# Gathered blocks of a graph layer: plain gathers and a direct adding DMA in place of adding gathers

**Trace summary.** One profiled execution on the slowest core, in us unless ns is written; L12 is line 12 of the kernel. 1 busy time (PEld: TensorE's weight loads), 2 busy tenths in 40 slices (PEclk: granted clock), 3 DMA queues, 4 the chain that ended last, 5 costly groups with the idle time before them and its releaser, 6 DMA issues.

```text
span 1242.8 us, 19853 instructions
## 1 busy us (share of the span) xinstructions
PE 979.7 (79%) x6771; PEld 826.3 (66%) x6772; DVE 831.3 (67%) x1710; ACT 509.1 (41%) x998; POOL 746.4 (60%) x526
## 2 busy tenths in 40 slices
PE   8889963965946928919929749569398999999997
PEld 7777842854835827817727537458277999999996
DVE  7878843944936818809729549368266787788876
ACT  6774421422423414404304324224137566555661
POOL 3331888888888888888888888888820111111111
PEclk9999985996977978969959969879789999999999
DMA  7199554555555454555545545554543111111110
GB/s 252 56 243 159 82 87 68 89 84 79 87 77 86 80 81 82 81 81 90 81 72 91 85 73 88 82 82 80 76 142 119 40 42 48 51 42 46 38 42 30
DMA packets 100719, 105.54 MB, mean 85 GB/s; under 512 B 10404, under 2 KB 96830, under 8 KB 100638
## 3 DMA queue, kind: packets, MB, share of 16 engines
q0 software_dynamic: 63360, 68.90, 35.0%
q1 hardware_dynamic: 37278, 35.58, 9.1%
HBM read 78.78 MB, written 25.67 MB: 84 GB/s over the span
## 4 chain that ended last, share of the span: by engine, by line
PE 61%; issue 20%; DVE 9%; POOL 5%; DMA 3%; ACT 2%; DVEq 0%; ACTq 0%; SPq 0%; POOLq 0%
PE banks L1968 28%; PE banks L2077 10%; PE banks L1944 7%; PE banks L2091 7%; POOL partial L807 5%; PE banks L2096 4%; PE banks L1809 3%; DMA h_rows<-tab 2%; DVE hot_src L982 2%; DVE hot_key L982 2%; PE banks L1980 1%; PE banks L1915 1%; ACT gf L1739 1%; ACT gh L1737 1%; PE banks L1799 0%
## 5 line engine op out<-in xcount | busy, mean ns | idle before, releaser
L807 POOL DMA_INDIRECT partial<-h_rows,node_row x360 | 617.7, 1716 | 132.6 <-issue 109.4
L1968 PE MATMUL banks<-tab,adj 128*128 128x512 f32 x1960 | 498.8, 405 | 1.3 <-ACT adj L1680 1.3
L1675 ACT CAST adj<-banks 128x784 fp32r<-128x784 f32 x312 | 239.1, 817 | 563.9 <-PE banks L1944 561.4
L1968 PEld LDWEIGHTS banks<-tab,adj 128*128 128x128 f32 x1960 | 364.2, 192 | 74.2 <-DVE tab L1095 1.5
L982 DVE TENSOR_TENSOR hot_src<-iota_src,turned 128x2048 bf16<-128x2048 bf16 x160 | 194.8, 1218 | 34.1 <-PE banks L1944 33.5
L1980 PE MATMUL banks<-extra_row,hot_extra 128*128 128x256 f32 x18 | 10.7, 699 | 235.4 <-issue 202.5
L1236 DVE TENSOR_TENSOR partial<-partial 128x512 f32<-128x512 f32 x9 | 6.2, 692 | 252.4 <-DMA partial<-h_rows,node_row 252.4
L1980 PEld LDWEIGHTS banks<-extra_row,hot_extra 128*128 128x128 f32 x18 | 4.5, 310 | 238.9 <-issue 238.9
L1944 PEld LDWEIGHTS banks<-hot_key,hot_src 128*128 128x128 bf16 x2496 | 126.6, 101 | 46.5 <-issue 32.6
L982 DVE TENSOR_TENSOR hot_key<-iota_key,turned 128x1568 bf16<-128x1568 bf16 x160 | 154.8, 968 | 0.0
L1944 PE MATMUL banks<-hot_key,hot_src 128*128 128x98 bf16 x2496 | 150.0, 213 | 3.8 <-DVE hot_key L982 3.1
(11 more groups left out here) (258 smaller groups left out, 1168.5 us busy)
## 6 DMA issues: line engine op xcount, KB each, us to landing
xin<-in_x SPq DMA_DIRECT2D x49, 128.0 KB
x_dram<-x SPq DMA_DIRECT2D x49, 128.0 KB
x1f<-x_dram POOLq DMA_DIRECT2D x16, 384.0 KB, 3.7
out<-res SPq DMA_DIRECT2D x48, 128.0 KB, 1.7
partial<-h_rows,node_row POOLq DMA_INDIRECT x360
h_rows<-tab SPq DMA_DIRECT2D x5, 1024.0 KB, 12.9
h_rows<-tab POOLq DMA_DIRECT2D x5, 1024.0 KB, 16.4
W1a<-in_W POOLq DMA_DIRECT2D x8, 512.0 KB, 6.1
```

The source lines that it names most:

```text
L807: g.indirect_dma_start(out=partial[:, u, a, :], out_offset=None, in_=h_rows, in_offset=bass.IndirectOffsetOnAxis(ap=node_row[:, u, k:k + 1 ...
L1675: s.copy(adj[k][:, :].rearrange("p (q n) -> p q n", n=P)[:, :, at:at + 2 * BANK_NODES].rearrange("p q (b n) -> p q b n", b=2), bank_pairs[ ...
L1968: last = mm(acc[k][:, :], adj[k][:, q * P:(q + 1) * P], tab[:, q, :], start=(at == 0), stop=(at == T - 1), skip_group_check=True)
```

**Old kernel.**

| What | Value |
|---|---|
| median of three runs | 1246.22 us (1243.05 to 1249.0) |
| profiled execution, its time and its span | 1244.34 us, 1242.8 us |
| busy share of the span: TensorE, VectorE, ScalarE, GpSimd | 79%, 67%, 41%, 60% |
| first and last start of an adding gather (L807) | 121.3 us, 899.1 us |
| VectorE idle ahead of L1236 until the gathers landed | 252.4 us in 9 waits |
| adding DMA of a table part to `h_rows`, 1024 KB, issue to landing (median) | 16.4 us |
| DMA engines' mean busy share in most slices of the stage | 0.5 |

**Reference program.**

```python
h = layernorm(x) @ W
out = segment_sum(h[src] * (dinv[src] * dinv[dst])[:, None], dst, num_segments=N) + b
x = x + where(out > 0, out, prelu_a * out)
```

**Change tried.** The gathers no longer add. A block now has 40 rows per node: its own row (loaded as before) and 39 fetched ones, in ten groups of four. The first group lands in the four partial sums themselves; each later group lands in one of three buffers of four rows (`fetched`), and one direct DMA from SBUF to SBUF adds the whole buffer to the partial sums. That DMA is issued after the next group's gathers, waits for its four gathers and for the add before it; a buffer is used again once its add has landed. The partial sums need no clearing. Gathered blocks are every sixth block from block 8 on, seven in all, with 42 dense blocks instead of 40, and the rounds of one are spread over five dense windows.

```diff
-SUMMED = 40
-GFIRST, GCYCLE = 5, 5
-PARTIALS = 5
+SUMMED = 39
+GFIRST, GCYCLE = 8, 6
+WIDE = 4
+GROUPS = (SUMMED + 1) // WIDE
+FETCHED = 3
...
-                def add_round(m, k):
...
-                    if m or k >= PARTIALS:
-                        pool.wait_ge(partial_in[a], landings(m, k) - 16)
+                def fetch_round(m, r):
+
+                    k, group = m % 2, r // WIDE
+                    if r == 1:
+                        pool.wait_ge(node_row_made, m + 1)
+                        if m >= 2:
+                            pool.wait_ge(epi, GATHERED[m - 2] * EPI + (2 * EPI + 2))
+                    if group == 0:
+                        into, landed = partial[:, k, r, :], partial_in[k]
+                    else:
+                        n = group_number(m, group)
+                        into, landed = fetched[:, n % FETCHED, r % WIDE, :], fetched_in[n % FETCHED]
+                        if r % WIDE == 0 and n >= FETCHED:
+                            pool.wait_ge(group_added, (n - FETCHED + 1) * 16)
                     g.indirect_dma_start(
-                        out=partial[:, u, a, :], out_offset=None, in_=h_rows,
-                        in_offset=bass.IndirectOffsetOnAxis(ap=node_row[:, u, k:k + 1], axis=0),
-                        bounds_check=last_row, compute_op=ALU.add).then_inc(partial_in[a], 16)
+                        out=into, out_offset=None, in_=h_rows,
+                        in_offset=bass.IndirectOffsetOnAxis(ap=node_row[:, k, r - 1:r], axis=0),
+                        bounds_check=last_row).then_inc(landed, 16)
+
+                def add_group(m, group):
+
+                    k, n = m % 2, group_number(m, group)
+                    pool.wait_ge(fetched_in[n % FETCHED], (n // FETCHED + 1) * 16 * WIDE)
+                    if group == 1:
+                        pool.wait_ge(own_in[k], m // 2 * 16 + 16)
+                        pool.wait_ge(partial_in[k], (m // 2 + 1) * 16 * (WIDE - 1))
+                    if n:
+                        pool.wait_ge(group_added, n * 16)
+                    g.dma_start(partial[:, k, :, :], fetched[:, n % FETCHED, :, :], accum_op=ALU.add).then_inc(group_added, 16)
...
-                    for m, k in rounds(i):
-                        add_round(m, k)
-                        if k == SUMMED - 1:
+                    for m, r in rounds(i):
+                        fetch_round(m, r)
+                        if r % WIDE == WIDE - 1:
+                            if r // WIDE > 1:
+                                add_group(m, r // WIDE - 1)
+                            elif r // WIDE == 0 and m:
+                                add_group(m - 1, GROUPS - 1)
+                        if r == SUMMED:
                             load_extra_rows(m)
+                add_group(NGATH - 1, GROUPS - 1)
...
                 def add_partials(m):
-                    for a in range(PARTIALS):
-                        dve.wait_ge(partial_in[a], block_landings(m, a))
+                    dve.wait_ge(group_added, group_number(m + 1, 1) * 16)
...
-                def clear_partials(m):
```

More of the change, by code:

```diff
@@ L139, in rounds, with group_number @@
         m, j = divmod(i, SLOTS_PER)
[L140 to L147, removed]
+        n = GROUPS * WIDE
+        return [(m, r) for r in range(max(1, n * j // SLOTS_PER), n * (j + 1) // SLOTS_PER)] if m < NGATH else []
+    def group_number(m, group):
+        return m * (GROUPS - 1) + group - 1
+    assert SUMMED + 1 == GROUPS * WIDE
     assert T % 4 == 1 and T == NG * GT + 1 and NG % 2 == 0
@@ L178, in gnn_ffn_kernel @@
         eps = sb("eps", [P, 1])
-        no_sum = sb("no_sum", [P, 1])
         neg_half = sb("neg_half", [P, 1])
@@ L284, in gnn_ffn_kernel @@
         xmv = room("xmv", [P, T, 2])
-        partial = room("partial", [P, 2, PARTIALS, D])
+        before_extra = room("before_extra", [P, NGATH, P], BF16)
+        room = tenants(ROOM_AT, ADJ_AT)
+        partial = room("partial", [P, 2, WIDE, D])
+        fetched = room("fetched", [P, FETCHED, WIDE, D])
         node_src = room("node_src", [P, 2, SUMMED], I32)
@@ L289, in gnn_ffn_kernel @@
         hot_extra = room("hot_extra", [P, 2, P])
-        before_extra = room("before_extra", [P, NGATH, P], BF16)
         has_edge = room("has_edge", [P, SUMMED])
@@ L427, in gnn_ffn_kernel @@
         node_row_made = sem("node_row_made")
-        partial_clear = sem("partial_clear")
         own_in = [sem(f"own_in{k}") for k in range(2)]
-        partial_in = [sem(f"partial_in{a}") for a in range(PARTIALS)]
+        partial_in = [sem(f"partial_in{k}") for k in range(2)]
+        fetched_in = [sem(f"fetched_in{u}") for u in range(FETCHED)]
+        group_added = sem("group_added")
         partials_added = sem("partials_added")
@@ L504, in gnn_ffn_kernel @@
         res_free = sem("res_free")
-        N_FIRST = 7
+        N_FIRST = 6
         NODE_AT, EXTRA_AT = P, 2 * P
@@ L691, in _ @@
             pool.sem_inc(prep, 2 * PREP)
-            for buf, value in ((ident[:, :], 0.0), (eps[:, :], LN_EPS), (no_sum[:, :], 0.0), (one_few[:, 0, :], 1.0), (ones[:, :], 1.0), (W[:, :, 0:1], -1.0 / (D * ROOT))):
+            for buf, value in ((ident[:, :], 0.0), (eps[:, :], LN_EPS), (one_few[:, 0, :], 1.0), (ones[:, :], 1.0), (W[:, :, 0:1], -1.0 / (D * ROOT))):
                 g.memset(buf, value).then_inc(first_consts, 1)
@@ L796, in add_low_rows @@
                                 accum_op=ALU.add).then_inc(h_summed, 16)
-                def add_round(m, k):
-                    u, a = m % 2, k % PARTIALS
-                    if k == 0:
+                def fetch_round(m, r):
+                    k, group = m % 2, r // WIDE
+                    if r == 1:
                         pool.wait_ge(node_row_made, m + 1)
-                        pool.wait_ge(own_in[u], m // 2 * 16 + 16)
-                        pool.wait_ge(partial_clear, m + 1)
-                    if m or k >= PARTIALS:
-                        pool.wait_ge(partial_in[a], landings(m, k) - 16)
-                    g.indirect_dma_start(
-                        out=partial[:, u, a, :], out_offset=None, in_=h_rows,
-                        in_offset=bass.IndirectOffsetOnAxis(ap=node_row[:, u, k:k + 1], axis=0),
-                        bounds_check=last_row, compute_op=ALU.add).then_inc(partial_in[a], 16)
+                        if m >= 2:
[7 more added lines that the diff above has]
+                            pool.wait_ge(group_added, (n - FETCHED + 1) * 16)
+                    g.indirect_dma_start(
+                        out=into, out_offset=None, in_=h_rows,
+                        in_offset=bass.IndirectOffsetOnAxis(ap=node_row[:, k, r - 1:r], axis=0),
+                        bounds_check=last_row).then_inc(landed, 16)
@@ L1233, in add_partials @@
                     k = m % 2
-                    for a in range(PARTIALS):
-                        dve.wait_ge(partial_in[a], block_landings(m, a))
+                    dve.wait_ge(group_added, group_number(m + 1, 1) * 16)
                     v.tensor_tensor(partial[:, k, 0:2, :], partial[:, k, 0:2, :], partial[:, k, 2:4, :], ALU.add).then_inc(partials_added, 1)
                     dve.wait_ge(extra_summed, m + 1)
-                    v.tensor_tensor(partial[:, k, 4, :], partial[:, k, 4, :], extra_ps, ALU.add).then_inc(partials_added, 1)
-                    dve.wait_ge(partials_added, m * 3 + 2)
-                    v.tensor_tensor(partial[:, k, 1, :], partial[:, k, 1, :], partial[:, k, 4, :], ALU.add).then_inc(partials_added, 1)
+                    dve.wait_ge(partials_added, m * 2 + 1)
+                    v.tensor_tensor(partial[:, k, 1, :], partial[:, k, 1, :], extra_ps, ALU.add).then_inc(partials_added, 1)
                 def partial_sum(m):
-                    dve.wait_ge(partials_added, m * 3 + 3)
+                    dve.wait_ge(partials_added, m * 2 + 2)
                     x1_sum(GATHERED[m], partial[:, m % 2, 0:2, :].rearrange("p a d -> p (a d)"), 0)
@@ L1702, in counts @@
                             deviation(d - 1)
-                        if s_ == 2 and beside and GATHERED.index(d - 1) + 2 < NGATH:
-                            clear_partials(GATHERED.index(d - 1) + 2)
                 keep_edges(0)
@@ L1708, in _ @@
                 keep_first(BANKS - 1)
-                for m in range(2):
-                    clear_partials(m)
                 for b in range(1, ND):
@@ L1978, in sum_extra @@
                     if m:
-                        pe.wait_ge(partials_added, m * 3 - 1)
+                        pe.wait_ge(partials_added, m * 2)
                     mm(extra_ps, hot_extra[:, m % 2, :], extra_row[:, m % 2, :], start=True, stop=True, skip_group_check=True).then_inc(extra_summed, 1)
```

**Forecast.** GpSimd was taken to bound the stage before, nearly balanced with TensorE after. Stalls -229 us, restarts -28 and two dense windows +29 gave 1018 us; about 20 us for a late last block made 1038 us, range 1012 to 1105.

**Outcome.** The kernel now needs 18.2% less time.

The kernel after takes 1018.41 us (median of four runs, 1017.19 to 1021.56) against 1245.23 us before on the same chip: ratio 0.818, 95% interval 0.8151 to 0.8208. That is 226.8 us less.

What follows compares the result with a forecast made beforehand.

Steps and rivals of the forecast that it cites:

- GpSimd as the limit of the stage: In the stage of dense and gathered blocks, GpSimd, not TensorE, sets the pace: 87 us per gathered block.
- The way from there to TensorE's standstill: VectorE waits in order at the sum of partials, so next one-hot tiles and TensorE wait: 25.4 us per cycle.
- The price of a plain gather: On GpSimd, a plain gather of 128 rows was to cost 1.05 to 1.25 us instead of 1.72 us.
- A block was forecast at 75 to 83 us: GpSimd's time per gathered block: 39 gathers at 1.35 to 1.55 us, nine adding DMAs, some 11 us of other fetches.
- An adding DMA: GpSimd's cost for each of nine direct adds per block, estimated at about 1.3 us including a gap.
- The other fetches: GpSimd's remaining fetches per gathered block, besides gathers and adds, put at some 11 us.
- the 0.37 us of the prediction: Time between GpSimd's adding gathers in the kernel before, taken as some 0.37 us.
- The gain: Nine stalls go (-229 us), their slow restarts go (-28), two more dense windows come (+29), giving 1018 us.
- slow restarts: After each of nine TensorE standstills, about 3 us of slow restart was to go, 28 us in all.
- The 20 us added: About 20 us on top of 1018 us, for the last gathered block coming a little late at 79 us a block.
- The way to slower: Chained adds of 16.4 us each: 63 take 1033 us, kernel ends near 1500 us; chance of slower 0.04.

**Why the prediction was right, and where steps missed.**

The main cause: in the kernel before, GpSimd paced the whole stage. Its gathers followed each other with pauses of 0.30 us, and two engines waited for them: VectorE at the sum of a block, 252.4 us in nine waits, and TensorE ahead of the small matmul for the nodes with more neighbours, 235.4 us in nine. The change cut GpSimd's work from nine blocks of 86.4 us to seven of 76.3 us, and TensorE's own time became the limit. Each half alone leaves GpSimd the pace: with seven blocks but adding gathers the kernel took 1115.3 us (131 us gained), with plain gathers and direct adds but nine blocks 1130.2 us (116 us gained). The two gains add up to 248 us; 227 us were had together, since at that point TensorE takes over. Taking the adding away altogether, with seven blocks and the sums of these blocks left out, gave 1019.2 us, no gain over the 1018.4 us of the kernel after.

One standstill of the kernel before (start, duration, what, idle time ahead of it):

```profile
466.61 1.04 POOL L782 DMA_INDIRECT extra_row<-h_rows,extra_src  x1 [0.30 <-issue]
...
468.55 0.69 DVE L1236 TENSOR_TENSOR partial<-partial 128x512 f32<-128x512 f32 x1 [27.29 <-DMA partial<-h_rows,node_row]
...
469.57 1.19 PE L1980 MATMUL banks<-extra_row,hot_extra 128*128 128x256 f32 x2 [25.51 <-issue]
...
471.60 1.22 DVE L982 TENSOR_TENSOR hot_src<-iota_src,turned 128x2048 bf16<-128x2048 bf16 x1
```

Right behind a block's last gather GpSimd fetches the rows of the nodes with more neighbours (L782). These fetches land 2.8 to 2.9 us after their start, here at about 469.5 us, and TensorE's small matmul on the rows (L1980) starts then. So TensorE and VectorE wait side by side for the same stretch of GpSimd's program. How long either would have stood without the other's wait was not tried.

Point by point:

- GpSimd as the limit of the stage: right, by these runs.
- The way from there to TensorE's standstill, by the one-hot tiles that VectorE makes only after its wait: this step missed. The standstills of the kernel before ended at the small matmul, with the landing of rows that GpSimd fetched; in the one shown that was 2 us before VectorE began a new tile. With seven blocks and adding gathers the way did run over VectorE: it waited 120.1 us for edges, and TensorE for its tiles.
- The price of a plain gather, 1.05 to 1.25 us for 128 rows, from a single plain fetch of 1.04 us: right, at the upper end, 1.25 us. With the adding alone taken out of the old gathers, and the sums so left out, they fell from 1.72 to 1.22 us and the kernel to 1056.4 us, so it is the adding that cost.
- A block was forecast at 75 to 83 us and took 76.3 us, partly by luck: two terms were too large. An adding DMA, put at about 1.3 us with a pause, costs 1.01 us and follows the last gather without a pause: nine take 9.3 us, not 11.7. The other fetches, put at 11 us, take the remaining 6.4 us. The 39 gathers with their pauses take 60.6 us, about the upper bound of their forecast. The pause between gathers in the kernel before was 0.30 us; the 0.37 us of the prediction contain one wait of 23.2 us ahead of the first gather.
- The gain, 229 us of standstills and 28 us of slow restarts less 29 us for two more windows: the sum, 1018 us, is the measured time to within a microsecond, which is luck in part. The standstills come to 235.4 us, as the first takes 32.9 us and not 25.4, and TensorE's other idle time grew by 4 us: its idle time, the span less its busy time, fell from 263.1 to 31.4 us. A cycle of five windows takes 75.1 us, not 73.5 us. No run separated the restarts. An estimate: two windows of 14.65 us more should have added 29.3 us to TensorE's busy time, which grew by 4.6 us, so some 25 us went with the restarts.
- The 20 us added because "the last gathered block, at 79 us a block, still comes a little late": this step failed. The last block was ready at about 659 us and VectorE came at 664.9 us. GpSimd took 76.3 us a block, not 79, while the five windows beside it took 75.1 us; so it lost hardly anything of the lead that it had. It did come late with edges of the dense blocks: VectorE waited 28.1 us for them in eight waits. With seven blocks and no adding at all GpSimd was done 53 us sooner still, these waits fell to 1.2 us and the time stayed the same, so the lateness cost nothing that can be measured. That left the forecast 20 us too high, at 1038 us, with the measured time inside its range.
- The way to slower, a chain of adds of 16.4 us each: it did not occur. An add of 512 KB landed in 4.7 to 5.9 us where the chain of waits shows it, one was issued every 8.3 us on average, and GpSimd waited about 7 us for landings in all. The 16.4 us had been measured on adds twice as large into DRAM, with other adds and stores of the same table in flight.

The clock followed the standstills. The kernel before, three stretches of one cycle: inside a standstill, just after it, and the rest (length, busy us of TensorE, its weight loads, VectorE, ScalarE and GpSimd, granted clock, DMA share, GB/s):

```profile
446.00:469.00 23.00, 0.00 (x0) 0.00 (x0) 0.45 (x1) 0.00 (x0) 19.04 (x14) 0.54 0.50 76
469.50:477.00 7.50, 7.42 (x45) 5.98 (x45) 5.94 (x12) 1.81 (x4) 6.30 (x4) 0.63 0.40 55
477.00:531.00 54.00, 54.00 (x418) 43.66 (x415) 47.34 (x84) 25.66 (x41) 46.07 (x27) 1.00 0.53 90
```

TensorE did nothing for 23 us, and the granted clock there is near its lower level of 1.2 GHz; its mean is still low (0.63) over the first 7.5 us of new work, and full afterwards. Over the execution the clock rose from 0.898 to 0.995, as fits the missing standstills. Its part of the gain is the smaller one: nine times 7.5 us at 0.63 instead of 1.00 is some 25 us of 227, an estimate from this one cycle that agrees with the one above.

**What to carry to other kernels.**

When one engine paces a stage, count its work as pieces times price, and set beside it the time of the engine that would take over: the gain ends where they meet, and two measures that are each worth over 100 us then give less than their sum. Here an adding indirect DMA cost 0.49 us more of GpSimd's time than a plain one; four plain gathers and one direct add for them cost less, where there is room for buffers. After such a change look again at which product of the busy engine is awaited, and by whom: two engines can wait for it side by side, and moving the blocks alone turned a wait for sums into a wait for edges, which only the engine's order of work explained.

**What the runs showed of the hardware that was not expected.**

The same gather takes longer while VectorE works. The kernel before, gathers begun in a standstill, when VectorE waited (444 to 466 us; min/median/max ns):

```profile
L807 POOL DMA_INDIRECT partial<-h_rows,node_row x11: 1534/1553/1558, 444.8 to 464.7; - x11
```

And in the rest of that cycle, with VectorE busy:

```profile
L807 POOL DMA_INDIRECT partial<-h_rows,node_row x26: 1553/1712/2348, 474.5 to 530.2; - x26
```

All eleven lie within 24 ns of each other; of the others many are longer, by up to 0.8 us. TensorE and ScalarE stand in the standstill too; the kernel after, where TensorE hardly pauses, tells them apart. There 18 of the 273 gathers meet no instruction of VectorE and take 1.007 to 1.014 us; 50 meet some, but no one-hot comparison (L1007), and take at most 1.18 us; the 205 that meet one take 1.01 to 2.03 us, with a median of 1.21 us. TensorE is at work during all of them. So the long ones go together with VectorE's one-hot comparisons; the cause was not tried. The Trainium skill, SBUF — State Buffer, section "Who interferes with whom", says that a VectorE instruction with two inputs in SBUF contends with a GpSimd instruction that reads SBUF. The trace agrees so far as one-hot comparisons of two SBUF inputs are most of VectorE's work in the stage (35 of 54 us in the cycle from 444 to 531 us of the kernel before) and a gather takes its row numbers from SBUF; which port was held, no run here shows.
